# Scores of a second cross-attention: from block-diagonal queries over 128 rows to 32-row tiles of one head

## The diff under test

Each head gets a 32-row tile of its own. `kstack` is laid out anew: within the 32 rows of a head, feature d holds four rows (high key, low key, high key, one), so each transfer of 32 rows goes to every fourth partition, and the ones are written once and copied by six more transfers. The query `q_rows` has the same rows (high, high, remainder, bias) and is no longer block-diagonal. A score matmul takes 32 rows and 128 columns, four of them in different row tiles; both halves of the heads are made together for one key block, so units are ordered in pairs. The query is projected batch by batch, VectorE prepares batch 0 and GpSimd batch 1. To get the heads into tile order, the key weights are loaded in four transfers with runs of 8 numbers, and the query weights are laid out by GpSimd.

```diff
-        qbd = A.take("qbd", (P, B, 4, 4, S), F32R)
+        q_rows = A.take("q_rows", (P, B, 4, S), F32R)
+        q_high = A.take("q_high", (P, B, 4, S), F32R)
+        q_part = A.take("q_part", (P, B, 4, S))
+        q_raw = A.take("q_raw", (P, 4, S))
...
-        q1s = A2.take("q1s", (P, 4, T), F32R)
+        wq1_rows = A2.take("wq1_rows", (P, 4, P))
...
-        def spread_q(engine, i):
-
-            b, g = i // 4, i % 4
-            return engine.tensor_tensor(qbd[:, b, g, :, :], bc(q1s[:, g, b * S:(b + 1) * S], 1, 4),
-                                        bc(headsel[:], 2, S), ALU.mult)
...
-        UNITS = NBLK
         COMBOS = B * 2
-        NU = COMBOS * UNITS
-        SIDE = tuple(range(0, NU - 6, 6))
+        NU = COMBOS * NBLK
+        SIDE = tuple(range(0, 25, 6)) + tuple(range(32, 57, 6))
...
+        def combo(m):
+
+            return m // (2 * NBLK) * 2 + m % 2
+
+        def block_of(m):
+
+            return m % (2 * NBLK) // 2
+
+        def of_combo(c):
+
+            return [weighed_nth(m) for m in range(NU) if combo(m) == c]
...
-            get(wkvo1[:], "wkvo1", "l1w")
+            get(wkvo1[:, 1:3, :], "wkvo1", "l1w", ins["wkvo1"][:, 1:3, :])
+            for g in range(4):
+                get(wkvo1[:, 0, HR * g:HR * g + HR].rearrange("p (r d) -> p r d", r=4), "wkvo1", "l1w",
+                    ins["wkvo1"][:, 0, :].rearrange("p (r g d) -> p g r d", r=4, g=4)[:, g, :, :])
...
             sp.wait_ge(mo_proj, 1)
+            sp.wait_ge(ones_done, 1)
+            for b in range(B):
+                for g in range(3):
+                    keys = slice(b * CTX, (b + 1) * CTX)
+                    sp.dma_start(kstack[3:P:4, g, keys].bitcast(F32), kstack[3:P:4, 3, keys].bitcast(F32))\
+                        .then_inc(ones_in[b], 16)
             sp.wait_ge(kv_act, FILLS.index("k7") + 1)
             sp.wait_ge(k1_split, NKV)
+
             for i in range(B * 4):
                 g, keys = i % 4, slice(i // 4 * CTX, (i // 4 + 1) * CTX)
-                for t in (0, 2, 1):
+                for t in range(3):
                     part = k1_lo if t == 1 else k1_hi
-                    sp.dma_start(kstack[32 * t:32 * t + 32, g, keys].bitcast(F32),
-                                 part[32 * g:32 * g + 32, keys].bitcast(F32)).then_inc(kstack_in[i], 16)
+                    sp.dma_start(kstack[t:P:4, g, keys].bitcast(F32),
+                                 part[HR * g:HR * g + HR, keys].bitcast(F32)).then_inc(kstack_in[i], 16)
...
                     last.then_inc(kv_psum, 1)
 
             pe.wait_ge(load["ctxT2"], 16)
-            pe.wait_ge(load["l1w"], 16)
+            pe.wait_ge(load["l1w"], 16 * 5)
 
             fill(0)
             keep_warm(0, 2)
...
-            pe.wait_ge(load["wq1"], 16)
+            pe.wait_ge(wq1_laid, 4)
             turn_xn(3)
-            for g in range(4):
-                last = mm(ps[:, 2 + g // 2 * 2, (g % 2) * T:(g % 2 + 1) * T], wq1[:, g, :], xnT[:],
-                          start=True, stop=True)
-                if g % 2:
-                    last.then_inc(q1_psum, 1)
+            for b in range(B):
+                for g in range(4):
+                    last = mm(ps[:, 2 + 2 * b, g * S:(g + 1) * S], wq1_rows[:, g, :], xnT[:, b * S:(b + 1) * S],
+                              start=True, stop=True)
+                last.then_inc(q1_psum, 1)
+
+            def slot_read(m):
+
+                if m in SIDE:
+                    pe.wait_ge(relu_done, side_nth(m))
+                else:
+                    pe.wait_ge(w1_done, main_nth(m))
 
             def scores1(m):
 
-                c, k = m // UNITS, m % UNITS
-                b = c // 2
-                if m >= 3:
-                    if m - 3 in SIDE:
-                        pe.wait_ge(relu_done, side_nth(m - 3))
-                    else:
-                        pe.wait_ge(w1_done, main_nth(m - 3))
-                if m == 0:
-                    pe.wait_ge(ones_done, 1)
+                b, k = m // (2 * NBLK), block_of(m)
+                for i in range(2):
+                    if m + i >= 3:
+                        slot_read(m + i - 3)
                 if m == 2:
-                    pe.wait_ge(q1s_done, 2)
-                for a in range(2):
-                    g = 2 * (c % 2) + a
+                    pe.wait_ge(q1b_read, 1)
+                if k == 0:
+                    pe.wait_ge(q_made[b], 1)
+                    pe.wait_ge(ones_in[b], 48)
+                at = b * CTX + k * P
+                for g in range(4):
                     if k == 0:
-                        if 4 * b + g >= 2:
-                            pe.wait_ge(qbd_pool, 4 * b + g - 1)
-                        else:
-                            pe.wait_ge(qbd_done, g + 1)
                         pe.wait_ge(kstack_in[4 * b + g], 48)
-                    at = b * CTX + k * P
-                    last = mm(ps[:, 2 * (m % 3) + a, :], kstack[:, g, at:at + P],
-                              qbd[:, b, g, :, :].rearrange("p h s -> p (h s)"), start=True, stop=True)
-                last.then_inc(s1_psum, 1)
+                    for r in range(4):
+                        rows, bank = slice(HR * r, HR * r + HR), 2 * ((m + r // 2) % 3) + r % 2
+                        last = mm(ps[:, bank, g * S:(g + 1) * S], kstack[rows, g, at:at + P], q_rows[rows, b, g, :],
+                                  start=True, stop=True)
+                        if g == 3 and r % 2:
+                            last.then_inc(s1_psum, 1)
 
             def weigh_v(m):
 
 
-                c, k = m // UNITS, m % UNITS
+                c, k = combo(m), block_of(m)
                 b, n = c // 2, weighed_nth(m)
-                first = n == min(weighed_nth(i) for i in range(c * UNITS, (c + 1) * UNITS))
+                first, final = n == min(of_combo(c)), n == max(of_combo(c))
                 if first and c >= 2:
                     pe.wait_ge(o1_copied, c - 1)
...
-                                  start=first and a == 0, stop=n == combo_weighed(c) and a == 1)
+                                  start=first and a == 0, stop=final and a == 1)
                 last.then_inc(pv1_done, 1)
 
             pe.wait_ge(acc_zero, 1)
             pe.wait_ge(zeroed, 4)
             for m in range(0, NU + WEIGH_LAG + 1, 2):
-                for i in range(2):
-                    if m + i < NU:
-                        scores1(m + i)
+                if m < NU:
+                    scores1(m)
...
+            act.wait_ge(q1_psum, 2)
+            copy(q_raw[:].rearrange("p g s -> p (g s)"), ps[:, 4, :]).then_inc(q1b_read, 1)
...
-                if m % UNITS == SIDE_LAG and m >= UNITS:
-                    copy_o1(m // UNITS - 1)
+                if m == 2 * NBLK + 4:
+                    copy_o1(0)
+                    copy_o1(1)
...
-            pool.wait_ge(mo_proj, 1)
-            pool.wait_ge(xm_done, E0 // 2)
-            nc.gpsimd.memset(kstack[96:128, :, :].rearrange("p g n -> p (g n)").bitcast(F32), 1.0).then_inc(ones_done, 1)
+            nc.gpsimd.memset(kstack[:, 3, :].bitcast(F32), 1.0).then_inc(ones_done, 1)
+
+
+            nc.gpsimd.tensor_tensor(nb_parts[:, 1:2], nbias[:], nb_hi[:].bitcast(F32), ALU.subtract).then_inc(nb_done, 1)
+            nc.gpsimd.tensor_scalar(nb_parts[:, 0:1], nb_hi[:].bitcast(F32), 1.0, None, ALU.mult).then_inc(nb_done, 1)
+            pool.wait_ge(nb_done, 2)
+            pool.wait_ge(kinds_done, 5)
+            nc.gpsimd.tensor_tensor(nb_parts[:], nb_parts[:], row_kind[:, 0:2], ALU.mult).then_inc(nb_done, 1)
+            pool.wait_ge(nb_done, 3)
+            nc.gpsimd.tensor_tensor(nb_rows[:], nb_parts[:, 0:1], nb_parts[:, 1:2], ALU.add).then_inc(nb_done, 1)
+            nc.gpsimd.tensor_scalar(q_signs[:, 0:1], row_kind[:, 4:5], SCALE1, None, ALU.mult).then_inc(nb_done, 1)
+            nc.gpsimd.tensor_tensor(q_signs[:, 1:2], row_kind[:, 2:3], row_kind[:, 3:4], ALU.add).then_inc(nb_done, 1)
+            pool.wait_ge(nb_done, 6)
+            nc.gpsimd.tensor_tensor(q_signs[:, 1:2], q_signs[:, 1:2], row_kind[:, 4:5], ALU.subtract).then_inc(nb_done, 1)
+            pool.wait_ge(nb_done, 7)
+
+            pool.wait_ge(load["wq1"], 16)
             pool.wait_ge(h0_psum, NF)
-            nc.gpsimd.tensor_scalar(q1s[96:128, :, :], bc(zeros[96:128, :], 1, 4), nb_rows[96:128, :], None, ALU.add)\
-                .then_inc(nb_done, 1)
-
-            pool.wait_ge(q1s_done, 2)
-            pool.wait_ge(nb_done, 6)
-            spread_q(nc.gpsimd, 2).then_inc(qbd_pool, 1)
+            for g in range(4):
+                one = wq1[:].rearrange("p r (t q) -> p r t q", t=4)[:, :, 0, DA * g:DA * g + DA]
+                nc.gpsimd.tensor_scalar(wq1_rows[:, g, :].rearrange("p (r d t) -> p r d t", r=4, d=DA), bc(one, 3, 4),
+                                        1.0, None, ALU.mult).then_inc(wq1_laid, 1)
...
-                if n + 3 < B * 4:
-                    spread_q(nc.gpsimd, n + 3).then_inc(qbd_pool, 1)
+                if n == 0:
```

(93 more changed lines are left out.)

## The program it belongs to

```python
def _L1_xattn_ref(iQ, iK, mask, Wq, Wkv, Wo, nbias):
    H, ADIM = 16, 8
    rq = (iQ @ Wq.T).reshape(b, q, H, ADIM)
    kv = (iK @ Wkv.T).reshape(b, s, 2, H, ADIM)
    rk, rv = (kv[:, :, 0], kv[:, :, 1])
    scores = jnp.einsum('bqhd,bshd->bhqs', rq, rk) / sqrt(ADIM)
    scores = jnp.where(mask[:, None, :, :], jnp.float32(-1e+32), scores)
    t = jax.nn.relu(scores + nbias[0])
    t = t * t
    attn = t / (t.sum(-1, keepdims=True) + 1e-32)
    o = jnp.einsum('bhqs,bshd->bqhd', attn, rv).reshape(b, q, H * ADIM)
    return o @ Wo.T
...
x = x + _L0_xattn_ref(layernorm(x), ctx, ...)
x = x + _L0_attn_ref(layernorm(x), ...)
x = x + _L0_ffn_ref(layernorm(x), ...)
x = x + _L1_xattn_ref(layernorm(x), ctx, mask, ...)
x = x + _L1_attn_ref(layernorm(x), ...)
x = x + _L1_ffn_ref(layernorm(x), ...)
```

## The kernel as it stood

| | us |
|---|---|
| median of three runs (lowest to highest) | 425.05 (424.05 to 425.58) |
| the profiled execution: its own time | 423.58 |
| the profiled execution: its span | 421.8 |
| busy: TensorE, VectorE, ScalarE, GpSimd | 389.5, 329.5, 261.2, 229.0 |
| first projection of this stage's keys on TensorE | 231.22 |
| first and last key copy issued | 259.45, 286.15 |
| normalised input of the stage ready on TensorE's side | 298.64 |
| first score matmul, last of VectorE's units done | 303.19, 373.5 |

### One profiled run, no edit

How to read it: one execution, slowest core, us unless ns; L and a number is a source line. 1 busy time by engine, 2 the same in 40 slices (tenths; PEclk the granted TensorE clock), 3 DMA queues, 4 the chain that set the end, 5 groups by cost and what they waited for, 6 DMA issues and landing times.

```text
span 421.8 us, 8012 instructions
## 1 busy us (share of the span) xinstructions
PE 389.5 (92%) x3110; PEld 317.9 (75%) x3110; DVE 329.5 (78%) x492; ACT 261.2 (62%) x382; POOL 229.0 (54%) x139
## 2 busy tenths in 40 slices
PE   8987999999998999999898888999599999976996
PEld 6765899999997899999897566864366666654795
DVE  3799888898987888987562656997798988953764
ACT  3576788777778778777661355110189989953343
POOL 0032889999779987886430500870097775600034
PEclk9999999999999999999999999999889999999999
DMA  6948877887998778887498003994610000010000
GB/s 201 270 123 199 195 179 177 193 190 178 214 213 176 173 174 183 194 183 167 127 393 322 0 2 62 213 225 100 257 62 2 3 3 2 3 34 0 2 0 14
DMA packets 20014, 57.04 MB, mean 135 GB/s; under 512 B 6528, under 2 KB 8104, under 8 KB 18312
## 3 DMA queue, kind: packets, MB, share of 16 engines
q1 hardware_dynamic: 19976, 56.53, 53.7%
HBM read 18.63 MB, written 0.13 MB: 44 GB/s over the span
## 4 chain that ended last, share of the span: by engine, by line
PE 67%; DVE 11%; SPq 6%; ACT 5%; DMA 5%; issue 4%; POOL 2%; POOLq 0%; ACTq 0%; DVEq 0%
PE ps L948 7%; PE ps L969 6%; PE ps L670 6%; PE ps L672 5%; PE ps L671 5%; PE ps L648 5%; PE ps L649 5%; PE ps L650 5%; SPq L521 4%; PE ps L1042 4%; PE ps L902 3%; PE ps L911 3%; DVE max L1499 3%; DVE y_sq L1489 2%; DMA wkvo_sb<-in_wkvo 2%
## 5 line engine op out<-in xcount | busy, mean ns | idle before, releaser
L390 POOL TENSOR_TENSOR dT_lo<-z_sq,dT_hi 128x1024 fp32r<-128x1024 f32 x56 | 133.3, 2400 | 31.3 <-ACT dT_hi L1071 31.2
L1136 ACT ACTIVATE y_sq<-ps,nmax 128x1024 f32<-128x1024 f32 x64 | 70.8, 1113 | 40.9 <-DVE nmax L1528 38.6
L1499 DVE TENSOR_REDUCE max<-ps 128x1 f32<-128x1024 f32 x64 | 77.9, 1218 | 20.0 <-PE ps L650 19.9
L670 PE MATMUL ps<-dT_hi,ctx_hi 128*128 128x256 f32 x256 | 74.3, 290 | 2.1 <-POOL dT_lo L390 2.1
L1489 DVE STREAM_TRANSPOSE y_sq<-y_sq 128x1024 f32<-128x1024 f32 x60 | 74.0, 1234 | 0.0
L672 PE MATMUL ps<-dT_hi,ctx_lo 128*128 128x256 f32 x256 | 72.4, 283 | 0.0
L671 PE MATMUL ps<-dT_lo,ctx_hi 128*128 128x256 f32 x256 | 72.3, 283 | 0.0
L1646 DVE SCALAR_TENSOR_TENSOR w_ring<-ps,mask_sb 128x1024 f32<-128x1024 f32 x54 | 63.0, 1219 | 5.5 <-PE ps L948 4.3
L1071 ACT ACTIVATE dT_hi<-z_sq 128x1024 fp32r<-128x1024 f32 x60 | 61.5, 1059 | 2.7 <-PE ps L672 2.5
L1268 ACT ACTIVATE p_ring<-w_ring 128x1024 f32<-128x1024 f32 x54 | 55.9, 1056 | 4.5 <-DVE w_ring L1646 2.6
L648 PE MATMUL ps<-ctxT_hi,qk_hi 128*128 128x512 f32 x128 | 52.5, 410 | 4.0 <-ACT y_sq L1136 3.6
(11 more groups left out here) (212 smaller groups left out, 627.5 us busy)
## 6 DMA issues: line engine op xcount, KB each, us to landing
z_sq<-y_sq SPq DMA_DIRECT2D x240, 128.0 KB, 2.4
w_sb<-in_w SPq DMA_DIRECT2D x2, 2048.0 KB, 14.9
kstack<-k_hi SPq DMA_DIRECT2D x16, 256.0 KB, 5.0
ctx_raw<-in_ctx_nat SPq DMA_DIRECT2D x8, 256.0 KB, 8.2
ctxT_raw<-in_ctx_t SPq DMA_DIRECT2D x1, 2048.0 KB, 7.7
kstack<-k_lo SPq DMA_DIRECT2D x8, 256.0 KB, 5.0
wg_sb<-in_wg SPq DMA_DIRECT2D x1, 1088.0 KB, 4.8
wu_sb<-in_wu SPq DMA_DIRECT2D x1, 1088.0 KB, 7.1
```

The lines of the kernel that those rows point to most:

```text
L390: return engine.tensor_tensor(d_ring(dT_lo, m), z_chunk(m), d_ring(dT_hi, m), ALU.subtract)
L670: mm(acc, hi[:, k, :], dT_hi[m % 3][:, cols], start=(k == 0), stop=False)
L1136: nc.scalar.activation(out_t, keys, ACT.Exp, bias=nmax[:, hs % 2:hs % 2 + 1], scale=SCALE0, accum_out=rowsum[:, hs, p:p + 1]).then_inc(exp ...
L1499: return v.tensor_reduce(max2[:, 2 * (hs % 2) + p:2 * (hs % 2) + p + 1], slot(2 * hs + p), AX.XY, ALU.max)
```

## On the chip

Change in run time: +0.7%.

| | before | after |
|---|---|---|
| median of 19 runs (lowest to highest), us | 425.5 (423.38 to 427.99) | 429.14 (425.37 to 431.71) |
| span of the profiled execution, us | 421.8 | 428.8 |
| TensorE's granted clock over that span | 0.991 | 0.968 |
| VectorE idle ahead of its mask operation, us | 5.5 | 11.0 |

The changed kernel takes 1.007 of the time before, with a 95% interval of 1.004 to 1.0101: about 3 us slower. Ratios leave out single runs that lie more than 1.5% above the fastest run of the same kernel. The profiled execution of the changed kernel took 430.83 us, more than its median, and that of the kernel before 423.58 us, less than its median, so the difference of the two spans, 7 us, overstates the change.

What follows compares the result with a forecast made beforehand. A loop of VectorE, ScalarE and TensorE was taken to set the time where the change acts. Sum: 3.6 - 2.3 - 0.6 = +0.7 us, so about 425.6 us, range 421 to 431.

Steps and rivals of the forecast that it cites:

- short runs at twice their price: Key weight load: strongest way to slower, 7 us in front of everything behind the key weights, 429.5 us; slower overall 0.45.
- The steady rounds, 0.6 us off: Second cross-attention's score stage: TensorE can give back at most 0.43 us per six-unit round; 0.6 us counted for the stage.
- Ahead of the stage, 2.3 us off: Projection and query before the first score: only batch 0 stands ahead, half a projection about 1.05 us; 2.3 us off.
- The weight load, 3.6 us more: Key weights ahead of the key projections: 2,048 runs of 32 bytes, at 28 ns a packet on 16 engines, add 3.6 us.
- The copies of keys and ones: Transfers of ones and strided key rows: land before they are needed, copies issued by 286 us; no time added.

## Afterwards

### Why the prediction's range held and its reasons did not

The prediction forecast 425.6 us and no change that counts, as a sum: 0.6 us off the steady stage, 2.3 off ahead of it, 3.6 more for the weight load. (Its 0.7 us on top of the 425.05 us it started from are 425.75, not 425.6.) Measured were 429.14 us, 1.007 of the time before, with an interval of 1.004 to 1.0101. The time lies in the range, and close to the 429.5 that stood for short runs at twice their price, but not by that mechanism. That it came so near is luck: 3.6 us were counted for a load that cost nothing, and 3.8 us in the stage were not counted.

**The main cause.** The stage with the change became longer, by first rounds at half clock and by two new waits. In the profiles it takes 72.31 us from its first to its last mask operation where it took 68.47, 3.8 us more, and the way to its first mask operation 1.1 us less. The 2.7 us that are left are close to the 3 us, 0.7%, that the timed runs lost.

First, the small score matmuls leave TensorE with gaps of 1.11 and 1.40 us between its first pairs of units. It works without a gap only from 308.04 us, where the kernel before does from 305.03, and it stays at half clock for longer: the granted clock from 305 to 313 us is 0.59 where it was 0.79. At half clock a pair of units costs more than VectorE's two operations of 2.36 us, as TensorE's rows of the timeline after show, the score matmuls of a pair and then its weighing:

```profile
308.04 1.12 PE L968 MATMUL ps<-q_rows,kstack 32*128 32x128 f32 x16 [1.40 <-DVE w_ring L1676]
309.10 1.91 PE L990 MATMUL ps<-p_ring,v 128*18 128x128 f32 x32
310.94 1.12 PE L968 MATMUL ps<-q_rows,kstack 32*128 32x128 f32 x16
311.99 1.68 PE L990 MATMUL ps<-p_ring,v 128*18 128x128 f32 x32
313.61 0.67 PE L968 MATMUL ps<-q_rows,kstack 32*128 32x128 f32 x16
```

From one pair to the next, 308.04 to 310.94, are 2.90 us. VectorE waits 0.45, 0.17, 0.59 and 0.94 us in these rounds. Before, it worked through six units there without a wait: the large score matmuls ran one after another, and the clock was back by the first weighing, at 308.64 us.

Second, two further waits in the stage come with the change. GpSimd makes the whole query of batch 1 after its first side unit (every sixth unit is one, with its Relu on ScalarE and its mask and square on GpSimd) and so holds up the third (VectorE waits 1.49 us), and both output copies of batch 0 fall together at the change of batch (1.54 and 1.26 us).

With the query of batch 1 made in four pieces and the copies two units earlier, both of these waits went (the stage took 69.87 us), but the kernel took 428.29 us (1.0054 of before, 1.0017 to 1.009), and this interval overlaps that of the changed kernel. With matmuls of zeros on TensorE at the start of the stage as well, which held the clock at 1.00 there, it took 425.09 us (0.9993, interval 0.9965 to 1.0021). So with the two waits out and the clock held at the start the loss is gone. In the kernel before, the zeros ahead of and behind the query projection, without those between the first pairs, held the clock at 1.00 as well and gave nothing (1.0018, 0.9991 to 1.0044).

Over the whole execution the timed runs agree: the changed kernel was granted 0.971 in the median, the kernel before 0.984, and at an equal clock of 0.979 to 0.980 the medians are 426.5 us (6 runs) and 426.75 us (17 runs). This clock is a mean over everything, so it does not say in which stretch the loss falls.

The Trainium skill, TensorE: Matmul & The Clock Gate, section "Part 1: The HAM clock gate", says that the clock is throttled by default and that activity releases it. The two kernels agree with it, 0.59 of full clock with the gaps against 0.79 without. Work alone did not bring the clock back soon: with zeros added only to each unit's weighing, behind the same gaps, TensorE was busy for 7.73 of the 8 us from 305 to 313 at a clock of 0.61, and the time was 429.55 us.

**The steady rounds, 0.6 us off: right.** The forecast was that VectorE's loop with ScalarE and TensorE leaves nearly nothing for faster scores. A steady round of six units takes 6.33 us where it took 6.37, 0.4 us over ten rounds. The 16 score matmuls of a pair of units take 0.60 us from their start to the weighing at full clock, where 0.53 was priced.

**The start of the stage and the change of batch: left out.** The prediction priced rounds at full clock only and took the stage as ten equal rounds. This is the step that failed: the first rounds ran at half clock, GpSimd's preparation and the two output copies held up the loop, and the stage came out 3.8 us longer in the profiles, 72.31 against 68.47, where 0.6 us less was forecast.

**Ahead of the stage, 2.3 us off: half of it.** From query projection to first mask operation 5.19 us were measured for 6.32, 1.1 us off. The term was mis-sized in the projection of batch 0, the only one left ahead of the first scores. It was priced at 1.05 us, but VectorE reads it 2.11 us after its start (299.81 to 301.92), just as long as before: four weight groups of half the columns are half of all the work, as two groups of all the columns were.

**The weight load, 3.6 us more: wrong.** It was forecast that 2,048 runs of 32 bytes would delay the key weights. They landed at 230.51 us, 0.6 us earlier than the single transfer before, 7.19 us after their issue against 7.27. With the weights in one transfer (all sizes the same, the heads in another order) the changed kernel took 429.2 us, the load 7.45 us, and TensorE waited 0.80 us for it, against 0.54. The price per short packet came from a stretch where the queue was otherwise idle. Here the load is issued at 223.32 us, behind 4 MB of expert weights and a mask of 0.5 MB issued by 212 us, the mask landing only at about 229.3. That this backlog hides the short runs is the likely reason, not one that was tried. The Trainium skill, DMA: Bandwidth & Descriptors, section "Why small descriptors are slow (HBM only)", tells of a fixed cost of each packet; no run here shows it on the path.

**The copies of keys and ones: right.** They were to land before they are needed. The last key copy is issued at 289.57 us, later than the 286 counted with, and the first score matmul follows at 304.19 without a wait for it.

**Left open.** In the profile with the query in pieces and the copies earlier, the way from query projection to last mask operation is as long as before, 74.82 for 74.79 us, yet that kernel is 0.5% slower: the rest of that profile stands at half clock ahead of the stage (69.0 us for 67.47) and behind it (51.62 for 48.32). The first cannot come from the stage, which is later. Half clock there comes and goes with the execution: the first six key projections, the same instructions, took 4.51 us in the changed kernel's profile (clock 0.62) and 2.81 in the one with zeros added to the weighing (clock 1.00), so 1.7 of the 7 us between the two spans are not shown to belong to the change. The tail was at half clock in some profiles of either kernel (51.25 us in the kernel before with zeros, 48.73 and 48.58 in two of the changed kernel), so one profile each does not tell how much of it the change brings. The zeros at the start took 1.0 us off the stage and 0.4 off the query's way in the profiles, while the time fell by 3.2 us; the tail of that profile was 1.7 us shorter. How the 3 us divide between the start, the two waits and the tail is not settled, and the zeros were not run without the other two edits.

### What to carry to other kernels

Before making an engine's work smaller, look whether that work also holds its clock: a stage that begins at half clock may need the matmuls that look wasteful, as this one did, and the first rounds have to be priced at half clock by themselves. A stage is not its steady round times a count; ask what each change of batch and each first round now waits for, above all which preparation has moved to an engine that already stands in the loop. Before you price the short runs of a transfer, look what stands ahead of it on its queue: here 2,048 of them cost nothing on the path.

### What was not expected of the hardware

Four row tiles side by side did not bring a pair of units to a quarter of its time; its matmuls took little longer than their weight loads. Weight loads and matmuls of one pair, from the timeline after at full clock:

```profile
327.15 0.56 PEld L968 LDWEIGHTS ps<-q_rows,kstack 32*128 32x128 f32 x16 [0.58 <-issue]
327.18 0.67 PE L968 MATMUL ps<-q_rows,kstack 32*128 32x128 f32 x16 [0.33 <-ACT w_side L1275]
```

Sixteen loads take 0.56 us and the sixteen matmuls 0.67. Before, a pair took 1.20 us, in four matmuls of 512 columns. The sixteen of 128 columns have as many columns in all, and four of them can run in different row tiles; a quarter of 1.20 would be 0.30 us. Whether the loads set the pace was not tried.

VectorE's mask operations also follow each other faster in the changed kernel: five take 5.75 us, 1.15 each, where they took 5.94, 1.19 each. The last eight of the kernel before, with no side unit among them, took 9.14 us, 1.14 each, so it is not the new layout alone. That it comes from scores that already stand ready is likely, but was not tried.
